# Groups of four edge chunks from two tiles instead of one, in the scatter pass and the attention of a two-layer graph network

## The chip, the cores and the metric

The kernel runs on one core of one Trainium2 chip. The metric is the device time of one execution in microseconds (us). Three runs of the kernel before gave 2647.36, 2647.99 and 2649.02 us, median 2647.99 us. The engines are named as in the profile: PE (TensorE; PEld is its weight load), DVE (VectorE), ACT (ScalarE), POOL (GpSimd), SP (SyncE, which only starts DMAs here).

## The reference, cut to what matters

There are 3125 nodes with 256 features and 50000 edges (src, dst), sorted by dst. Two layers follow each other, and each is a graph step and a mixture of experts. The change touches the edge work of both graph steps.

```
# layer 0, graph step: weighted sum over edges, then a dense update
gathered = edge_val[:, None] * x[edge_col]
e1 = segment_sum(gathered, edge_row)
out = (x - e1 * (learnable_diag + 1)) @ weight + bias

# layer 1, graph step: attention over the edges that end in a node, 8 heads of 32
alpha = <h[src], a_src> + <h[dst], a_dst> + sum(relu(edge_attr @ edge_W.T + edge_b) * h[dst])
alpha = leaky_relu(alpha, 0.2)
ex    = exp(alpha - segment_max(alpha, dst)[dst])
attn  = ex / segment_sum(ex, dst)[dst]
out   = segment_sum(h[src] * attn, dst) + bias
```

In layer 0 the edge's source here is `dst` and its target `src`, since the call passes (src, dst) as (row, col). So the pass over the edges sorted by dst makes messages from the node dst, and they are then summed by src.

## The kernel before

The 3125 nodes are 25 tiles of 128. The edges lie sorted by dst, so the edges of one tile are a stretch of them. Work on edges goes in groups of G = 4 chunks of 128 edges (GE = 512). A group belongs to one tile, so that one-hot matrices of 128 by 128 can pick or sum the tile's nodes by matmul; each tile's stretch is rounded up to whole groups, which makes NG = 122 groups. Four groups (BG) form a batch; there are 31 batches (the loops' `t`, with `j` the place in the batch).

`plan_edges` counts the edges per tile and derives for each group its tile (`gb`), its first edge (`starts`) and the offset of its nodes (`buckets`), in two copies: index 0 for the order by src, index 1 for the order by dst (`window_columns`, `window_rows`). Then `order_edges` sorts.

`message_rows` is the scatter pass. Per group SP loads 512 records (`load`), DVE builds one-hot matrices, PE turns them and multiplies them with the node rows of the group's tile (`products`), DVE scales the result, and POOL writes the 512 rows to DRAM with four indirect DMAs (line 839), each row to the place that it has in the order by src. The one-hot matrices are also stored in `etab` for later. After it, still in `message_rows`, the groups of the order by src are loaded and summed (lines 633 to 743).

`attention` runs over the same groups again in 122 + 10 steps. SP loads a group's matrices from `etab`; POOL gathers the rows h[src] with four indirect DMAs a group (line 1975), limited by buffers (`rows`, 12 slots) and by `s_prod`. The other three engines each run one written-out loop over steps s, in order, and meet by semaphores. In step s:

- PE: `offsets(s)` (line 2007), `encoders(s+1)` (line 1988, into the one buffer p_z), `destinations(s+1)` (line 1998), and last `sums(s-7)` (line 2045), which sums the finished messages of a group seven steps back into p_acc. At j = 0 and 1 come `line`, `tops` and `edge_tops` for the maxima of the batch before.
- ACT: `encodings(s+1)` (line 2075), which reads p_z; `own_tile(s+2)` (line 2081), a copy of the tile's node values; at j = 0, 1, 2 `copy_back`, `falls`, `exponents`; `weights(s-7)` (2090), `widen(s-6)` (2097), and last `keep_total(s-9)` (line 2113), which copies the running total of the group to its tile in `acc`.
- DVE: `products(s)` (lines 2163, 2165); at j = 0, 1, 2 `segments`, `maxima`, `differences` for the batch before; `messages(s-7)` (line 2212), `gathered(s-8)` (line 2229; at the first group of a batch lines 2223 and 2226), and after the last group of a batch `alphas` (lines 2174 to 2178).

`gathered(g)` adds the sum of group g in PSUM to the running total. Two total buffers alternate, so it waits until the total of group g-2 has been copied by ACT:

```
                if g >= 2:
                    dve.wait_ge(s_kept, g - 1)
```

`sums(g)` waits for the messages of its group and, as two p_acc buffers alternate, for `gathered(g-2)`.

Of the kernel before, what the change touches and what calls it, by code (L numbers as in the profile page):

```python
# [11 lines left out]
P = 128  # L12
N = 3125
C = 256
# [7 lines left out]
NG = (E + NT * (GE - 1)) // GE  # L22
H, D = 8, 32
# [9 lines left out]
NB = (NG + BG - 1) // BG  # L33
BC = BG * G
# [96 lines left out]
def window_columns(link, V, cst, total_ps, w, wide):  # L131
# [5 lines left out]
    total, ti, groups, ends, base, cmp, at, start = (  # L137
        w[m] for m in ("total", "ti", "groups", "ends", "base", "cmp", "at", "start"))
    ip = cst["ip"][:, 0:1]
    link(V.tensor_copy(total[:], total_ps[:, 0:K]))  # L140
    link(V.tensor_scalar(ti[:], total[:], float(GE - 1), None, ALU.add))
    link(V.tensor_scalar(ti[:], ti[:], GE.bit_length() - 1, None, ALU.arith_shift_right))
# [5 lines left out]
    link(V.scalar_tensor_tensor(base[:], groups[:], -float(GE), base[:], ALU.mult, ALU.add))  # L148
    link(V.tensor_scalar(cmp[:], ends[:], ip, None, ALU.is_le))
# [5 lines left out]
    link(V.scalar_tensor_tensor(start[:], ip, float(GE), start[:], ALU.mult, ALU.add))  # L155
# [4 lines left out]
def window_rows(link, V, row_ps, bucket, starti, gb):  # L160


    link(V.tensor_copy(gb, row_ps[0:1, 0:NG]))
    link(V.tensor_scalar(starti, row_ps[32:33, P:P + NG], float(E), None, ALU.min))
    link(V.tensor_scalar(bucket[:], row_ps[:, 0:NG], -float(P), None, ALU.mult))


def plan_edges(nc, a, A, cst, ek, rec1, tab1, mtab, mask, seen, buckets, starts, gbs, ewz, x, s_x, mean, scale, unsorted, dump):
# [10 lines left out]
    wide = [a.sb(f"wide{k}", [P, 2, P]) for k in range(2)]  # L179
# [15 lines left out]
    with nc.Block() as block:  # L195
# [53 lines left out]
        def _(dve):  # L249
# [41 lines left out]
            window_columns(link, V, cst, total_ps[0], w, wide[0]).then_inc(s_wide, 1)  # L291
            dve.wait_ge(s_sums, 2)
            dve.wait_ge(s_wide, 1)
            window_columns(link, V, cst, total_ps[1], w, wide[1]).then_inc(s_wide, 1)
            for k in range(2):
                dve.wait_ge(s_row, k + 1)
                window_rows(link, V, row_ps[k], buckets[k], starts[k], gbs[k][0:1, :])
# [6 lines left out]
        def _(pe):  # L304
# [17 lines left out]
            for k in range(2):  # L322
                pe.wait_ge(s_wide, k + 1)
                for m in range(2):
                    last = nc.tensor.transpose(row_ps[k][:, m * P:m * P + NG], wide[k][0:NG, m, :], cst["ident"][0:NG, 0:NG])
                last.then_inc(s_row, 1)
# [125 lines left out]
def message_rows(nc, a, A, cst, n, tab1, starts, buckets, gbs, dump, mtab, etab, segtab, ix1, penn, wts, s_w1, s_wts,  # L452
# [15 lines left out]
    ix, low = a.sb("ix", [P, NG, G], I32), a.sb("low", [P, BG, G])  # L468
# [21 lines left out]
    def groups(t):  # L490
        return range(t * BG, min(t * BG + BG, NG))
# [5 lines left out]
    def landed(eng):  # L497
        for s in range(RS):
            eng.wait_ge(s_free[s], 16 * G * ((NG - s + RS - 1) // RS))

    with nc.Block() as block:

        @block.sync
        def _(sp):
            def load(g):
                at = sp.value_load(starti[0:1, g:g + 1], min_val=0, max_val=E)
# [3 lines left out]
                if g >= 8:  # L510
                    sp.wait_ge(s_tile[g % 8], 16 * (g // 8))
                sp.dma_start(sorted1[:, g % SR, :], tab1[bass.ds(at, GE), :].rearrange("(p q) r -> p (q r)",
                                                                                 p=P)).then_inc(s_tile[g % 8], 16)
# [21 lines left out]
            for g in range(NG):  # L535
                if g + 9 < NG:
                    load(g + 9)
# [13 lines left out]
            for k in range(ES):  # L551
                sp.wait_ge(s_store[k], 16 * ((NG - k + ES - 1) // ES))
# [4 lines left out]
        def _(dve):  # L557
            link, V = Chain(dve, s_chain), nc.vector

            def records(t):  # L560

                gs = groups(t)
                for g in gs:
                    dve.wait_ge(s_tile[g % 8], 16 * (g // 8 + 1))
                at = slice(gs[0] % SR, gs[0] % SR + len(gs))
                place, real, pos = rows[:, at, :, 1], rows[:, at, :, 5], rows[:, at, :, 7]
                V.tensor_tensor(place, place, bc(nbucket[:, gs[0]:gs[-1] + 1], 2, G), ALU.add).then_inc(s_place, 1)
# [95 lines left out]
            for g in range(NG):  # L663
                t = g // BG
                if g + 2 < NG:
# [8 lines left out]
                if g % BG == 3 or g == NG - 1:  # L674
# [1677 lines left out]
```

## Time and profile before

| what | value |
|---|---|
| median of 3 runs | 2647.99 us |
| profiled execution | 2649.56 us |
| its span, first to last instruction | 2647.8 us |
| scatter pass, first to last indirect DMA issue of line 839 | 111.6 to 749.9 us |
| attention, first gather to last copy of a total | 1520.5 to 2195.0 us |
| mean granted TensorE clock | 0.88 of full speed |

The profiled execution is 1.57 us longer than the median, and 1.8 us of it lie outside the span. Busy shares of the whole span say little, since the two edge stages and the expert stages have different limits; the stages are read one by one below.

### The profile page before, as it was taken

Reading aid. Unit: us, or ns where it says so; the run is one execution under the profiler, and the core shown is the slowest. Engines: PE = TensorE matmul, PEld = TensorE weight load, DVE = VectorE, ACT = ScalarE, POOL = GpSimd, SP = SyncE. Lnnn points to the kernel's source line nnn. Section 1 sums busy time; section 2 is a strip of 40 time slices with the busy share of each in tenths; the row PEclk is TensorE's granted clock in tenths of the full one; section 3 lists DMA queues with packets and bytes.
Section 4 is the critical chain, followed back from the end, with each engine's and each line's share of the span. In section 5 each row is a group of like instructions: output and inputs, shape, how many; then the busy total and the mean of one; then the engine's idle time right before and its main releaser. Section 6 shows DMA issues by size and latency. Waiting matters only on the chain. (4 is left out here: it accounts for less than half of the span.)

```text
span 2647.8 us, 41403 instructions
## 1 busy us (share of the span) xinstructions
PE 1944.1 (73%) x12602; PEld 1495.4 (56%) x12602; DVE 1659.6 (63%) x3327; ACT 917.8 (35%) x2309; POOL 1299.4 (49%) x1284
## 2 busy tenths in 40 slices
PE   3366666666359987399952478888888887987997
PEld 1245454544247776299941256666666662327997
DVE  7555555555247768755549679999999996113222
ACT  7333333332100002033323545555555543332332
POOL 0377777777720000055542577777777750003332
PEclk9678788877779999599985699999999998998999
DMA  3255554544478862522242155555555536101111
GB/s 79 101 183 190 190 175 167 177 168 162 148 257 283 291 223 84 169 73 71 72 135 77 38 178 161 161 160 158 164 160 163 162 114 212 43 5 45 54 52 29
DMA packets 193702, 366.17 MB, mean 138 GB/s; under 512 B 51473, under 2 KB 103410, under 8 KB 193103
## 3 DMA queue, kind: packets, MB, share of 16 engines
q1 hardware_dynamic: 135514, 203.86, 24.0%
q0 software_dynamic: 57696, 159.65, 19.4%
q8 instruction: 106, 1.74, 0.3%
q14 instruction: 112, 0.92, 0.1%
q10 hardware_dynamic: 274, 0.00, 0.0%
HBM read 233.16 MB, written 131.16 MB: 138 GB/s over the span
## 5 line engine op out<-in xcount | busy, mean ns | idle before, releaser
L1975 POOL DMA_INDIRECT att_rows<-hdram,top_ix x488 | 499.2, 1023 | 149.9 <-issue 146.5
L839 POOL DMA_INDIRECT mtab<-first_w,msgs_ix x308 | 309.1, 1004 | 93.9 <-issue 89.9
L708 PE MATMUL msgs_p_m<-nodes_n,msgs_hott 128*128 x976 | 320.7, 486 | 38.4 <-issue 30.6
L2045 PE MATMUL att_p_acc<-att_msg,att_hot 128*128 128x264 f32 x976 | 254.9, 407 | 77.5 <-ACT att_msg L2090 55.2
L708 PEld LDWEIGHTS msgs_p_m<-nodes_n,msgs_hott 128*128 128x128 f32 x976 | 224.4, 242 | 91.6 <-issue 53.8
L1141 POOL IOTA route_column<- 128x50 f32 (+1 forms) x2 | 0.3, 172 | 526.7 <-ACTq L1137 526.7
L2045 PEld LDWEIGHTS att_p_acc<-att_msg,att_hot 128*128 128x128 f32 x976 | 180.6, 195 | 121.5 <-DVE att_msg L2212 58.5
L1370 PE MATMUL exp_y<-exp_own,exp_ht 128*128 128x256 f32 x1032 | 239.0, 380 | 2.4 <-issue 2.4
L2075 ACT ACTIVATE att_enc<-att_p_z 128x1024 f32<-128x1024 f32 x122 | 124.8, 1023 | 298.9 <-PE att_p_z L1988 298.9
L839 POOL DMA_INDIRECT mtab<-msgs_rw,msgs_ix x180 | 181.7, 1010 | 72.7 <-issue 51.2
L1370 PEld LDWEIGHTS exp_y<-exp_own,exp_ht 128*128 128x128 f32 x1032 | 188.7, 190 | 24.6 <-issue 3.1
L607 DVE TENSOR_TENSOR first_w<-msgs_p_m,msgs_sorted 128x1024 f32<-128x1024 f32 x77 | 94.3, 1225 | 153.8 <-PE msgs_p_m L708 148.6
L1393 ACT COPY exp_xt<-exp_turned 128x256 f32<-128x256 f32 x97 | 36.1, 372 | 358.8 <-PE exp_turned L1349 358.8
L2163 DVE TENSOR_TENSOR att_enc<-att_enc,att_p_h 128x1024 f32<-128x1024 f32 x122 | 148.7, 1219 | 13.0 <-PE att_p_h L1998 9.9
L2165 DVE TENSOR_REDUCE att_al<-att_enc 128x32 f32<-128x1024 f32 x122 | 148.8, 1220 | 4.2
L2212 DVE TENSOR_TENSOR att_msg<-att_rows,att_ex 128x1024 f32<-128x1024 f32 x122 | 149.0, 1222 | 1.1
L1305 DVE COPY exp_own<-ffn_w 128x2048 f32 x32 | 39.3, 1227 | 172.7 <-PE exp_y L1370 170.8
L743 PE MATMUL msgs_p_m<-first_w,msgs_hott 128*128 128x256 f32 x616 | 143.1, 386 | 1.2 <-issue 0.3
L772 ACT CAST msgs_hott<-msgs_p_hot 128x512 f32<-128x512 bf16 x122 | 71.4, 585 | 179.5 <-PE msgs_p_hot L698 174.2
L1360 PEld LDWEIGHTS exp_hidden<-exp_xt,exp_own 128*128 128x128 f32 x1040 | 127.7, 194 | 4.4 <-issue 1.1
L743 PEld LDWEIGHTS msgs_p_m<-first_w,msgs_hott 128*128 128x128 f32 x616 | 111.0, 190 | 32.1 <-issue 17.6
L1360 PE MATMUL exp_hidden<-exp_xt,exp_own 128*128 128x128 f32 x1040 | 128.0, 277 | 1.0 <-DVE exp_own L1297 1.0
(391 smaller groups left out, 4015.3 us busy)
## 6 DMA issues: line engine op xcount, KB each, us to landing
first_w<-mtab SPq DMA_DIRECT2D x77, 520.0 KB, 4.6
etab<-msgs_et SPq DMA_DIRECT2D x122, 288.0 KB, 2.2
att_hz<-etab SPq DMA_DIRECT2D x122, 288.0 KB, 3.0
msgs_rw<-mtab SPq DMA_DIRECT2D x45, 520.0 KB, 4.8
first_w<-in_L_ffn_w SPq DMA_DIRECT2D x16, 512.0 KB, 4.9
ffn0x_w<-in_L_ffn_w SPq DMA_DIRECT2D x16, 512.0 KB
ffn_w<-in_L_ffn_Wd SPq DMA_DIRECT2D x8, 1024.0 KB, 12.3
att_rows<-hdram,top_ix POOLq DMA_INDIRECT x488
```

What stands on the lines that cost most here:

```text
L607: V.tensor_tensor(rw[g % RS][:, :, 0:C], p_m[g % 2][:], bc(rows[:, g % SR, :, 6], 2, C), ALU.mult).then_inc(s_rw, 1)
L708: last = T.matmul(p_m[g % 2][:, q, :], hott[g % 2][:, q, :], node, start=True, stop=True)
L743: last = T.matmul(p_m[g % 2][:, 0, :], hott[g % 2][:, q, :], rw[g % RS][:, q, 0:C], start=(q == 0), stop=(q == G - 1))
L839: nc.gpsimd.indirect_dma_start(mtab, bass.IndirectOffsetOnAxis(ap=ix[:, g, q:q + 1], axis=0), rw[g % RS][:, q, :], None).then_inc(s_free[g ...
L1360: last = T.matmul(hidden[t % 2][:, f * P:(f + 1) * P], own1[:, k, f * P:(f + 1) * P], xt[t % 2][:, k * P:(k + 1) * P], start=(k == 0), sto ...
L1370: last = T.matmul(y[t % 2][:, 0:C], ht[t % 2][:, f, :], own2[:, f, :], start=(f == 0), stop=(f == FC - 1))
L1975: nc.gpsimd.indirect_dma_start(rows[:, g % RS, q, :], None, hdram, bass.IndirectOffsetOnAxis(ap=ix1[:, g, q:q + 1], axis=0)).then_inc(s_ro ...
L2045: last = T.matmul(p_acc[g % 2][:, 0:HW], hot[g % 2][:, q, :], msg[g % 2][:, q, :], start=(q == 0), stop=(q == G - 1))
L2075: S.activation(enc[g % 2][:], p_z[:], ACT.Relu).then_inc(s_enc, 1)
L2163: V.tensor_tensor(e[:], e[:], p_h[:], ALU.mult).then_inc(s_prod, 1)
L2165: V.tensor_reduce(al[t % 2][:, j * G:(j + 1) * G, :].rearrange("p q h -> p (q h)"), e[:].rearrange("p q (h d) -> p (q h) d", h=H), AX, ALU ...
L2212: V.tensor_tensor(msg[g % 2][:].rearrange("p q (h d) -> p q h d", d=D + 1)[:, :, :, 0:D], rows[:, g % RS, :, 0:C].rearrange("p q (h d) -> ...
```

## The change

A group keeps four chunks, but it is now made of GU = 2 units of 256 edges (UE), and each unit has a tile of its own. Each tile's stretch is rounded up to whole units: NU = 220 units, NUG = 110 groups and 28 batches. What was done once for a group's tile is done for each unit: SP starts two loads of records, PE's `products` reads two tiles, ACT makes two copies of node values (`own_tiles`, four node buffers in place of two), PE's `sums` closes a sum for each unit (two p_acc buffers, now alternating by unit), DVE adds two running totals (`gathered(u)`), ACT keeps two (`keep_totals`). The maxima of a batch are taken over eight units in place of four groups, and the table that says which units share a tile is made for each batch in place of once. On DVE the totals stand in front of `messages`. The matrices from `etab` have 9 slots in place of 10. The order by src, with its 122 groups, keeps its groups; the plan makes its tables with a shared helper, and the longer table by units in two pieces.

```
+UE, GU, UQ = 2 * P, 2, G // 2
+NU = (E + NT * (UE - 1)) // UE
+NUG = (NU + GU - 1) // GU
...
@@ plan_edges, DVE: a third set of columns, for units 128 to 219
+            window_ends(link, V, total_ps[1], w, UE)
+            window_columns(link, V, cst, w, UE, cst["ip"][:, 0:1], wide[1]).then_inc(s_wide, 1)
+            dve.wait_ge(s_wide, 2)
+            window_columns(link, V, cst, w, UE, later[:, 0:1], wide[2]).then_inc(s_wide, 1)
...
@@ message_rows, SP
             def load(g):
-                at = sp.value_load(starti[0:1, g:g + 1], min_val=0, max_val=E)
...
-                sp.dma_start(sorted1[:, g % SR, :], tab1[bass.ds(at, GE), :].rearrange("(p q) r -> p (q r)",
-                                                                                 p=P)).then_inc(s_tile[g % 8], 16)
+                for u in range(GU):
+                    at = sp.value_load(starti[0:1, g * GU + u:g * GU + u + 1], min_val=0, max_val=E)
+                    sp.dma_start(sorted1[:, g % SR, u * UQ * 8:(u + 1) * UQ * 8],
+                                 tab1[bass.ds(at, UE), :].rearrange("(p q) r -> p (q r)", p=P)).then_inc(s_tile[g % 8], 16)
...
@@ message_rows, PE
             def products(g):
-                b = pe.value_load(gb[0:1, g:g + 1], min_val=0, max_val=NT - 1)
-                node = n[:, bass.ds(b, 1), :].rearrange("p a c -> p (a c)")
+                node = []
+                for u in range(GU):
+                    b = pe.value_load(gb[0:1, g * GU + u:g * GU + u + 1], min_val=0, max_val=NT - 1)
+                    node.append(n[:, bass.ds(b, 1), :].rearrange("p a c -> p (a c)"))
...
@@ message_rows, POOL
-            for g in range(NG):
+            for g in range(NUG):
...
@@ attention, PE, sums
-                if g >= 2:
-                    pe.wait_ge(s_add, g - 1)
-                for q in range(G):
-                    last = T.matmul(p_acc[g % 2][:, 0:HW], hot[g % 2][:, q, :], msg[g % 2][:, q, :],
-                                    start=(q == 0), stop=(q == G - 1))
-                last.then_inc(s_acc, 1)
+                for u in range(g * GU, (g + 1) * GU):
+                    if u >= 2:
+                        pe.wait_ge(s_add, u - 1)
+                    for r in range(UQ):
+                        q = u % GU * UQ + r
+                        last = T.matmul(p_acc[u % 2][:, 0:HW], hot[g % 2][:, q, :], msg[g % 2][:, q, :],
+                                        start=(r == 0), stop=(r == UQ - 1))
+                    last.then_inc(s_acc, 1)
...
@@ attention, ACT
+            def own_tiles(g):
+                for u in range(g * GU, (g + 1) * GU):
+                    b = act.value_load(gb[0:1, u:u + 1], min_val=0, max_val=NT - 1)
+                    if g >= 2:
+                        act.wait_ge(s_adst, g - 1)
+                    S.copy(node[u % NS].rearrange("p k c -> p (k c)"),
+                           hparts[:, bass.ds(b, 1), :, :].rearrange("p a k c -> p (a k c)")).then_inc(s_node, 1)
...
+            def keep_totals(g):
+                for u in range(g * GU, (g + 1) * GU):
+                    b = act.value_load(gb[0:1, u:u + 1], min_val=0, max_val=NT - 1)
+                    act.wait_ge(s_add, u + 1)
+                    if u:
+                        act.wait_ge(s_kept, u)
+                    S.copy(acc[:, bass.ds(b, 1), :].rearrange("p a c -> p (a c)"), total[u % 2][:]).then_inc(s_kept, 1)
...
-                if 0 <= s - LAG - 2 < NG:
-                    keep_total(s - LAG - 2)
+                if 0 <= s - LAG - 2 < NUG:
+                    keep_totals(s - LAG - 2)
...
@@ attention, DVE
+                link(V.tensor_tensor(apart[0][:, 0:n, 0:n + 1], bc(past, 1, n), bc(known, 2, n + 1), ALU.is_equal))
+                link(V.tensor_scalar(apart[1][:, 0:n, 0:n + 1], apart[0][:, 0:n, 0:n + 1], -1.0, 2.0 * BIG, ALU.add, ALU.mult))
...
-            def gathered(g):
-                t, j = g // BG, g % BG
-                last, to = total[(g + 1) % 2], total[g % 2]
-                if g >= 2:
-                    dve.wait_ge(s_kept, g - 1)
+            def gathered(u):
+                t, j = u // BU, u % BU
+                last, to = total[(u + 1) % 2], total[u % 2]
+                if u >= 2:
+                    dve.wait_ge(s_kept, u - 1)
...
-                if 0 <= s - LAG < NG:
-                    messages(s - LAG)
-                if 0 <= s - LAG - 1 < NG:
-                    gathered(s - LAG - 1)
+                if 0 <= s - LAG - 1 < NUG:
+                    for u in range((s - LAG - 1) * GU, (s - LAG) * GU):
+                        gathered(u)
+                if 0 <= s - LAG < NUG:
+                    messages(s - LAG)
```

In the listings of the order, an instruction's semaphores carry the names of the stage that used them first. In the attention `order_free0` is s_z, `order_free1` s_enc, `place_chain` s_h, `place_count` s_prod, `place_sums` s_red, `place_fill` s_adst, `msgs_free10` s_dif, `msgs_free6` s_acc, `msgs_free9` s_ex, `msgs_free5` s_add and `msgs_free2` s_kept.

DVE in a step with j = 2 in the middle of the attention, before (lines 2163 and 2165 are `products`, 2204 `differences`, 2212 `messages`, 2229 `gathered`):

```order
L2163 TENSOR_TENSOR att_enc0<-att_enc0,att_p_h 128x1024 [waits order_free1,place_chain,msgs_free5]
L2165 TENSOR_REDUCE att_al1<-att_enc0 128x32 [waits place_count]
L2204 TENSOR_TENSOR att_al0<-att_al0,att_p_top 128x128 [waits msgs_store0]
L2212 TENSOR_TENSOR att_msg1<-att_rows,att_ex1 128x32x32 [waits msgs_free6,msgs_free9]
L2229 SCALAR_TENSOR_TENSOR att_total0<-att_total1,plan_bucket1,att_p_acc0 128x264 [waits msgs_free6,msgs_free2]
```

and the same step now (2252 is `gathered`, 2235 `messages`):

```order
L2183 TENSOR_TENSOR att_enc0<-att_enc0,att_p_h 128x1024 [waits order_free1,place_chain]
L2185 TENSOR_REDUCE att_al0<-att_enc0 128x32 [waits place_count]
L2227 TENSOR_TENSOR att_al1<-att_al1,att_p_top 128x128 [waits msgs_store0]
L2252 SCALAR_TENSOR_TENSOR att_total0<-att_total1,plan_bucket1,att_p_acc0 128x264 [waits msgs_free6,msgs_free2]
L2252 SCALAR_TENSOR_TENSOR att_total1<-att_total0,plan_bucket1,att_p_acc1 128x264 [waits msgs_free6,msgs_free2,msgs_free5]
L2235 TENSOR_TENSOR att_msg1<-att_rows,att_ex0 128x32x32 [waits msgs_free6,msgs_free9,msgs_free5]
```

There are two totals in place of one, each with a wait for s_kept, and the messages now stand behind them.

ACT in a step with j = 2, before (2075 `encodings`, 2081 `own_tile`, 2118 `exponents`, 2090 `weights`, 2097 `widen`, 2113 `keep_total`; the ISA rows hold the loaded register and the waits of the copy behind them):

```order
L2075 ACTIVATE att_enc1<-att_p_z 128x1024 [waits place_sums,order_free0]
L2081 ISA [waits place_fill]
L2081 COPY wts_wn<-heads_parts 128x792
L2118 ACTIVATE att_ex0<-att_al0 128x128 [waits msgs_free10]
L2090 COPY att_msg1<-att_ex1 128x32 [waits msgs_free6]
L2097 CAST att_hot0<-att_hz8 128x512 [waits msgs_free6,msgs_bias]
L2113 ISA [waits msgs_free2,msgs_free5]
L2113 COPY sum_acc<-att_total1 128x264
```

and now (2099 `encodings`, 2106 `own_tiles`, 2144 `exponents`, 2115 `weights`, 2122 `widen`, 2139 `keep_totals`):

```order
L2099 ACTIVATE att_enc1<-att_p_z 128x1024 [waits place_sums,order_free0]
L2106 COPY wts_wn<-heads_parts 128x792
L2106 COPY wts_logits<-heads_parts 128x792
L2144 ACTIVATE att_ex0<-att_al0 128x128 [waits msgs_free10]
L2115 COPY att_msg1<-att_ex1 128x32 [waits msgs_free6]
L2122 CAST att_hot0<-att_hz2 128x512 [waits msgs_free6,msgs_rows5]
L2139 ISA [waits msgs_free2,msgs_free5]
L2139 COPY sum_acc<-att_total0 128x264
L2139 COPY sum_acc<-att_total1 128x264
```

The step has two copies of node values and two copies of totals in place of one each; the copies of totals are still the last thing in it.

## Rows read from the trace of the kernel before

**Rows 1.** Page, its head.
```profile
span 2647.8 us, 41403 instructions
```
**Rows 2.** Windows: stretch, length, busy of PE, PEld, DVE, ACT, POOL, granted clock, DMA.
```profile
111.00:751.00 640.00, 383.36 (x2107) 289.92 (x2106) 328.79 (x784) 189.57 (x482) 490.81 (x488) 0.77 0.50 172
1570.00:2168.00 598.00, 495.74 (x4775) 383.11 (x4773) 553.12 (x815) 317.55 (x643) 461.30 (x449) 0.99 0.56 160
```
**Rows 3.** Indirect DMAs on POOL: durations, first and last start; busy, mean | idle before.
```profile
L839 POOL DMA_INDIRECT mtab<-msgs_rw,msgs_ix x180: 965/969/1483, 111.6 to 749.9; - x180
L1975 POOL DMA_INDIRECT att_rows<-hdram,top_ix x488 | 499.2, 1023 | 149.9 <-issue 146.5 <-DVE att_enc L2163 1.5 <-POOLq L1446 1.5
```
**Rows 4.** Waits, attention from 1560 to 2160: us in total, times, longest.
```profile
ACT att_enc L2075 <- PE att_p_z L1988: 280.8, 112, 8.1
```
**Rows 5.** Timeline of one step of the attention: start, duration, engine, line.
```profile
1815.39 2.02 PE L2045 MATMUL att_p_acc<-att_msg,att_hot 128*128 128x264 f32 x8 [1.09 <-ACT att_msg L2090]
1817.25 0.45 PE L2007 MATMUL att_p_adst<-wts_logits,att_hz 128*128 128x8 bf16 x12
1818.18 1.02 ACT L2075 ACTIVATE att_enc<-att_p_z 128x1024 f32<-128x1024 f32 x1 [2.24 <-PE att_p_z L1988]
1818.35 0.48 DVE L2229 SCALAR_TENSOR_TENSOR att_total<-att_total,plan_bucket,att_p_acc 128x264 f32<-128x264 f32 x1
1820.35 2.02 PE L2045 MATMUL att_p_acc<-att_msg,att_hot 128*128 128x264 f32 x8 [0.89 <-ACT att_msg L2090]
1820.48 0.41 ACT L2113 COPY sum_acc<-att_total 128x264 f32 x1
```
**Rows 6.** Timelines: two node copies in a row; messages and the sum behind them.
```profile
1520.95 0.85 ACT L2081 COPY wts_wn<-heads_parts 128x792 bf16 x1 [1.52 <-issue]
1521.71 0.85 ACT L2081 COPY wts_logits<-heads_parts 128x792 bf16 x1
...
1808.93 1.23 DVE L2212 TENSOR_TENSOR att_msg<-att_rows,att_ex 128x1024 f32<-128x1024 f32 x1
1810.21 2.05 PE L2045 MATMUL att_p_acc<-att_msg,att_hot 128*128 128x264 f32 x8 [0.70 <-ACT att_hot L2097]
```
**Rows 7.** Timeline at the attention's end: totals on DVE and their copies on ACT.
```profile
2192.15 0.43 DVE L2226 TENSOR_TENSOR att_total<-att_total,att_p_acc 128x264 f32<-128x264 f32 x1
2192.70 0.41 ACT L2113 COPY sum_acc<-att_total 128x264 f32 x1 [0.58 <-DVE att_total L2226]
2194.61 0.41 ACT L2113 COPY sum_acc<-att_total 128x264 f32 x1 [1.51 <-DVE att_total L2229]
```
**Rows 8.** Windows around a pause of PE, columns as in rows 2.
```profile
1538.00:1542.00 4.00, 0.16 (x2) 0.00 (x0) 0.12 (x1) 0.00 (x0) 2.99 (x4) 1.00 0.40 106
1542.00:1546.00 4.00, 3.06 (x24) 1.95 (x25) 3.56 (x6) 1.52 (x2) 3.09 (x4) 0.66 0.37 102
```
**Rows 9.** Timeline at the lower clock: a pause, offsets to encodings, one group's sums.
```profile
1542.94 0.33 PE L2014 MATMUL att_p_top<-top_ident,att_al 128*128 128x128 f32 x1 [4.78 <-DVE att_al L2178]
1543.11 0.46 PE L2007 MATMUL att_p_adst<-wts_wn,att_hz 128*128 128x8 bf16 x12
1544.48 1.02 ACT L2075 ACTIVATE att_enc<-att_p_z 128x1024 f32<-128x1024 f32 x1 [6.66 <-PE att_p_z L1988]
2183.89 9.98 PE L2045 MATMUL att_p_acc<-att_msg,att_hot 128*128 128x264 f32 x32 [0.52 <-DVE att_msg L2212]
2187.87 0.62 ACT L2097 CAST att_hot<-att_hz 128x512 f32<-128x512 bf16 x1 [2.96 <-PE att_p_acc L2045]
```
**Rows 10.** Timeline: offsets of step 9; then groups by line: busy, mean ns.
```profile
1570.35 0.45 PE L2007 MATMUL att_p_adst<-wts_logits,att_hz 128*128 128x8 bf16 x12
...
L2118 ACT ACTIVATE att_ex<-att_al 128x128 f32<-128x128 f32 x30 | 9.3, 311 | 1.4 <-DVE att_al L2204 1.4
L2223 DVE TENSOR_TENSOR att_total<-att_total,att_fall 128x264 f32<-128x264 f32 x31 | 13.2, 424 | 0.0
L2194 DVE TENSOR_TENSOR att_spread<-att_tops,att_apart 128x160 f32<-128x160 bf16 x30 | 13.3, 443 | 1.0
```

## What the time will be, and why

> **What bounds the kernel now.** I read the span first [rows 1], then the windows of the two edge stages [rows 2], then the indirect DMAs [rows 3], the waits [rows 4], and last the timeline of single steps [rows 5 to 7].
>
> The scatter pass is bound by POOL. Its 488 indirect DMAs start from 111.6 to 749.9 us [rows 3], one every 638.3 / 487 = 1.311 us, a group every 5.24 us. PE and DVE are busy for 383 and 329 of 640 us [rows 2] and have room.
>
> In the attention POOL's 488 gathers take 499.2 us and the idle time before them 149.9 us [rows 3], together 649.1 us, which is its whole stretch: 1.330 us a gather, 5.32 us a group. But two more things run at nearly the same pace. DVE is busy for 553 of 598 us [rows 2]. And PE and ACT form a loop: ACT waits 112 times, 280.8 us in all, for p_z [rows 4], because PE makes p_z for step s only after the sums of step s-1, and those sums wait for ACT's `weights` of the same step ("<-ACT att_msg L2090" [rows 5]). One turn of this loop, from one start of line 2045 to the next, is 1820.35 - 1815.39 = 4.96 us [rows 5]. So POOL's bound can only be cashed in the attention if that loop stays where it is. The reader should look for what a step hands to itself.
>
> **Scatter pass.** 12 groups fewer, 48 indirect DMAs at 1.311 us: -62.9 us [rows 3]. SP starts a second load for each group and PE reads a second tile number; both engines have room beside POOL's 5.24 us, PE 257 of 640 us [rows 2], so I price them at nothing. If the second read held PE up enough to bind, up to the whole 62.9 us would be lost. The longer plan (about ten more short DVE instructions) runs before a sort that DVE doesn't take part in; I take 0, at most 3 us. The stretch that sums by src keeps its 122 groups.
>
> **Attention, the loop that the change closes.** Before, `gathered(g)` in DVE's step s = g + 8 needs the copy of total g-2, which ACT makes in its step g + 7: one step earlier. Now DVE's step s adds the units of group s-8 and needs both totals of group s-9 copied. ACT's `keep_totals(s-9)` is the last work of its step s. And DVE puts these totals in front of `messages(s-7)`. So within one step everything stands in a row:
>
> sums (PE, s-1) -> offsets, encoders (PE, s) -> encodings, two node copies, weights, widen, keep (ACT, s) -> two totals, messages (DVE, s) -> sums (PE, s).
>
> Nothing in this row can run ahead: each engine is in order, ACT's first instruction of a step waits for PE's encoders, which stand behind the sums, which wait for the messages. I add it up at the pace of rows 5, from the start of line 2045:
>
> - To the start of ACT's encodings: 1818.18 - 1815.39 = 2.79 us; to the start of `keep`, 1820.48 - 1818.18 = 2.30 us; the copy itself 0.41 us [rows 5]. Together 5.50 us.
> - The second node copy on ACT: two in a row start 0.76 us apart [rows 6].
> - ACT's signal to DVE: a handover between these two took 2192.70 - 2192.58 = 0.12 us the other way [rows 7]; I take the same.
> - Two totals on DVE, 0.48 us each [rows 5], with their gaps 1.00 us. The second total's copy on ACT lies beside the first addition.
> - Messages to the start of the sums: 1810.21 - 1808.93 = 1.28 us [rows 6].
>
> Sum 8.66 us. Once in a batch come `copy_back`, `falls` and `exponents` on ACT, which I put at no more than the 0.31 us of exponents each, and line 2223 on DVE with 0.42 us [rows 10]: at most 1.35 us in four steps, some of it overlapped, so 0.30 us a step. That makes 8.96 us a step where the stage now has 5.32. The new work on the maxima (160 elements in the spread become 576) lies in the time that DVE then waits for ACT, and POOL is no longer late at all.
>
> **The clock.** PE is busy for 495.7 us in 598 us, that is 112 groups of 5.32 us [rows 2], 4.4 us a group. In a step of 8.96 us it therefore pauses for over 4.5 us, mostly in one piece, before every burst of sums. In this trace a pause of 4.78 us [rows 9] was followed by a stretch at 0.66 of full clock, after 1.00 in the stretch of the pause [rows 8], that is mostly at the lower level of 1.2 GHz; and the scatter pass, where PE is busy for 60% of the time, has 0.77 on average [rows 2]. So I expect most bursts to begin at 1.2 GHz. The price is in the trace: the sums of one group from 2183.89 to ACT's release at 2187.87 took 3.98 us [rows 9] in place of 2.02 [rows 5], +1.96 us. From offsets to encodings it is 1544.48 - 1543.11 = 1.37 us [rows 9] in place of 0.93 [rows 5], +0.44 us, in about half of the steps, since the clock can rise within the burst. I let 85 of 100 steps begin low: 0.85 x (1.96 + 0.22) = 1.85 us. A step is then 10.8 us. The bounds are 0 and 2.40 us, steps of 8.96 and 11.36 us.
>
> The Trainium skill, "TensorE: Matmul & The Clock Gate", section "HAM oscillation — how this bites in real kernels", describes a loop in which short bursts of matmuls alternate with waits, and in which every burst starts throttled. By that rule alone all steps would pay, and the total would come out near the upper bound below; rows 8 and 9 agree as far as single pauses go, but no row here shows a regular beat of this kind.
>
> **The sum.** Steps 9 to 108 turn in the full loop: 100 x 10.8 = 1080 us. Before them the stage runs from 1520.5 [rows 3] to 1570.35 [rows 10], 49.9 us, as now. Behind them come 9 steps without encoders, where the loop is sums (2.0 to 4.0 us), widen and keep (about 1.0), the handover, totals and messages (2.4): 5.4 to 7.4 us, taken as 6.4, 58 us. Together 1188 us. Before it was 1520.5 to 2194.61 + 0.41 = 2195.0 [rows 3, 7], 674.5 us. So the attention gains +513.5 us, the scatter pass gives -62.9 us, and the profiled execution's 2649.56 us become 3100.2 us. The median of the runs shown is 1.57 us less, which makes 3099 us.
>
> **Rivals.**
> - *The loop closes, but PE's clock stays up* (chance 0.18). For it: in the attention now the clock is 0.99 [rows 2], and `tops` and `edge_tops` break two pauses in four. Against: rows 8 and 9. Time: 50 + 896 + 49 = 995 us, +320 - 63, total about 2905 us.
> - *The loop closes, all bursts run low, or the scatter pass gives little back* (0.12). 50 + 1136 + 67 = 1253 us, +578 - 63: about 3163 us; with half of the scatter's gain lost 3195 us.
> - *The copies of totals don't hold DVE up, and only work is added* (0.08), the one case that is faster. It decides if ACT reaches `keep_totals` before DVE needs it, as before. Then the old loop of 4.96 us grows by the second node copy to 5.72 us, with 0.2 us of once-a-batch work to about 5.9; DVE has 4.94 us a group now (553 / 112 [rows 2]), plus 0.5 for the second total and under 0.4 for larger maxima (the spread at 0.44 us for 160 elements [rows 10], at most twice to three times that for 576, once in four steps), also about 5.8. 50 + 590 + 27 = 667 us, -7 - 63, total about 2577 us. Against it: the waits as written and as they stand in the order, where s_kept is waited for by both totals, in front of the messages.
> - *The change doesn't shorten the scatter pass at all*: then 63 us more on each case; contained in the second rival.
>
> **Chances.** The forecast, 3040 to 3150 us, has 0.62; with the rivals' 0.18, 0.12 and 0.08 that is the whole. The range 2890 to 3180 us leaves out the faster case and the far end of the second. What a measurement of this kernel can tell from no change is about 0.2%, 5 us. Slower by more: 0.91; faster by more: 0.08; within: 0.01, since no case lies there.
>
> **What will show it.** Right: in the attention DVE waits in each step, mostly in front of `gathered`, for ACT's copies of totals (over 3 us a step; now it never waits there); ACT's longest wait stays p_z; POOL waits for DVE; steps are 9 to 11 us apart; the granted clock of the stage falls from 0.99 to between 0.6 and 0.8, and line 2045's matmuls become longer; the scatter pass ends about 63 us sooner after its start, with POOL still gapless. Wrong: if DVE's wait for ACT's copies is not there, the main step has failed; if it is there and the clock is near 1.0, only the price of the bursts has; if the scatter pass has gaps on POOL in front of line 839's successor, its producers bind.

## The result, and the profile after

The changed kernel takes 3147.27 us (median; 3132.07 to 3150.7) beside 2648.23 us (2642.76 to 2652.97) for the kernel before: a ratio of 1.1867, 95% interval 1.1843 to 1.1892, about 499 us more. The prediction was 3099 us with a range of 2890 to 3180.

From the page of the kernel after: head, granted clock in 40 slices, then groups by line (busy, mean ns | idle before them, and what ended it). They answer to [rows 1, 3].

```profile
span 3143.9 us, 41678 instructions
...
PEclk9677776778999699956877787787778777798999
...
L2069 PE MATMUL att_p_acc<-att_msg,att_hot 128*128 128x264 f32 x880 | 406.6, 641 | 437.1 <-DVE att_msg L2235 437.1
L1997 POOL DMA_INDIRECT att_rows<-hdram,top_ix x440 | 423.9, 963 | 683.8 <-issue 681.5
L2252 DVE SCALAR_TENSOR_TENSOR att_total<-att_total,plan_bucket,att_p_acc 128x264 f32<-128x264 f32 x192 | 93.9, 489 | 394.0 <-ACT sum_acc L2139 379.8
```

POOL's gathers filled the attention before; now POOL is idle in front of them for longer than it is busy with them. The profile books this idle time under "issue", so it doesn't name the forecast wait for DVE. The timeline shows it indirectly: between 1560 and 2590 us POOL had 94 pauses of over 1.5 us, and each ended 0.77 to 1.08 us after DVE had finished line 2183 of a step, the product that `s_prod` counts. DVE waits for ACT's copies of totals, for which it never waited before; this is the line of the kernel before:

```profile
L2229 DVE SCALAR_TENSOR_TENSOR att_total<-att_total,plan_bucket,att_p_acc 128x264 f32<-128x264 f32 x91 | 43.9, 483 | 5.5 <-PE att_p_acc L2045 5.5
```

Windows of the scatter pass and of the attention's steps, columns as in [rows 2]:

```profile
112.00:720.00 608.00, 369.18 (x1898) 276.14 (x1896) 295.87 (x706) 169.97 (x433) 431.38 (x440) 0.75 0.48 164
1541.00:2600.00 1059.00, 623.61 (x4164) 451.62 (x4164) 577.13 (x858) 390.79 (x760) 385.55 (x402) 0.77 0.30 81
```

The granted clock of the attention fell from 0.99 to 0.77. In steps 9 to 107 no group's sums took less than 3.41 us, so every burst of sums ran in large part at the lower level of 1.2 GHz. The Trainium skill, "TensorE: Matmul & The Clock Gate", section "HAM oscillation — how this bites in real kernels", describes short bursts of matmuls that alternate with waits and start throttled each time. The rows after agree: the clock is 0.77, and the sums of a group take 3.53 us where they took 2.02 [rows 5].

Waits of the attention (1560 to 2590 us: us in total, times, longest), which answer to [rows 4]:

```profile
ACT att_enc L2099 <- PE att_p_z L2010: 632.4, 95, 7.3
PE att_p_acc L2069 <- DVE att_msg L2235: 387.3, 95, 4.9
DVE att_total L2252 <- ACT sum_acc L2139: 339.6, 82, 6.3
DVE att_total L2246 <- ACT sum_acc L2139: 89.4, 24, 4.0
```

Each of the three engines waits for the next: ACT for PE, PE for DVE, DVE for ACT. That is a closed ring, and the timeline of one step shows it in order (start, duration, engine, line; it answers to [rows 5]):

```profile
1999.93 1.02 ACT L2099 ACTIVATE att_enc<-att_p_z 128x1024 f32<-128x1024 f32 x1 [6.19 <-PE att_p_z L2010]
2000.85 0.84 ACT L2106 COPY wts_gabe<-heads_parts 128x792 bf16 x1
2001.59 0.85 ACT L2106 COPY att_node<-heads_parts 128x792 bf16 x1
2002.35 0.25 ACT L2115 COPY att_msg<-att_ex 128x32 f32<-128x32 f32 x1
2002.98 0.41 ACT L2139 COPY sum_acc<-att_total 128x264 f32 x1
2003.43 0.49 DVE L2252 SCALAR_TENSOR_TENSOR att_total<-att_total,plan_bucket,att_p_acc 128x264 f32<-128x264 f32 x1 [5.46 <-ACT sum_acc L2139]
2004.07 0.49 DVE L2252 SCALAR_TENSOR_TENSOR att_total<-att_total,plan_bucket,att_p_acc 128x264 f32<-128x264 f32 x1 [0.15 <-ACT sum_acc L2139]
2004.59 1.22 DVE L2235 TENSOR_TENSOR att_msg<-att_rows,att_ex 128x1024 f32<-128x1024 f32 x1
2005.87 3.53 PE L2069 MATMUL att_p_acc<-att_msg,att_hot 128*128 128x264 f32 x8 [4.66 <-DVE att_msg L2235]
2010.28 1.02 ACT L2099 ACTIVATE att_enc<-att_p_z 128x1024 f32<-128x1024 f32 x1 [6.30 <-PE att_p_z L2010]
```

ACT makes the encodings, two node copies, weights, widen and the copy; 0.45 us after the copy's start DVE adds both totals and makes the messages; then PE sums, at the lower clock, and makes the next encoders. Over the whole stage, the messages of steps 9 and 108 and the last copy of a total:

```profile
1550.72 1.22 DVE L2235 TENSOR_TENSOR att_msg<-att_rows,att_ex 128x1024 f32<-128x1024 f32 x1
...
2621.45 1.23 DVE L2235 TENSOR_TENSOR att_msg<-att_rows,att_ex 128x1024 f32<-128x1024 f32 x1
...
2690.06 0.41 ACT L2139 COPY sum_acc<-att_total 128x264 f32 x1 [1.38 <-DVE att_total L2252]
```

(2621.45 - 1550.72) / 99 = 10.82 us a step. The attention runs from its first gather at 1491.1 us to 2690.5, 1199.4 us where it took 674.5: +524.9. The scatter pass, by line 860 (first and last start, then what ended POOL's idle time, us and times), answers to [rows 3]:

```profile
L860 POOL DMA_INDIRECT mtab<-first_w,msgs_ix x280: 963/969/1434, 135.2 to 719.5; - x140
L860 POOL DMA_INDIRECT mtab<-msgs_rw,msgs_ix x160: 963/969/1383, 112.5 to 678.6; - x160
...
  ACT msgs_rw L817: 35.1, 16
  ACT first_w L817: 34.8, 23
```

The same two waits in the kernel before:

```profile
  ACT msgs_rw L796: 18.7, 3
  ACT first_w L796: 2.7, 9
```

The pass is 607.0 us from first to last start where it was 638.3: -31.3, half of what was forecast. POOL now waits for ACT's small copies for 70 us, where it waited 21 us before. +524.9 and -31.3 are 493.6 of the 496.1 us by which the span grew; the other 2.5 lie in the stretches before, between and behind.

### The profile page after: what moved, and what is told of

Read it like the earlier page. It is cut to its first block and busy times, and to the rows that moved or that the text cites. A ratio compares the mean times of both kernels' runs of the same rounds, so it can differ in the third digit from the quotient of the medians.

```text
span 3143.9 us, 41678 instructions
## 1 busy us (share of the span) xinstructions
PE 2085.5 (66%) x11884; PEld 1567.4 (50%) x11884; DVE 1674.4 (53%) x3335; ACT 990.5 (32%) x2412; POOL 1165.2 (37%) x1188
## 5 line engine op out<-in xcount | busy, mean ns | idle before, releaser
L2069 PE MATMUL att_p_acc<-att_msg,att_hot 128*128 128x264 f32 x880 | 406.6, 641 | 437.1 <-DVE att_msg L2235 437.1
L1997 POOL DMA_INDIRECT att_rows<-hdram,top_ix x440 | 423.9, 963 | 683.8 <-issue 681.5
L2069 PEld LDWEIGHTS att_p_acc<-att_msg,att_hot 128*128 128x128 f32 x880 | 267.7, 318 | 526.3 <-DVE att_msg L2235 460.1
L2099 ACT ACTIVATE att_enc<-att_p_z 128x1024 f32<-128x1024 f32 x110 | 112.6, 1023 | 682.0 <-PE att_p_z L2010 682.0
L860 POOL DMA_INDIRECT mtab<-first_w,msgs_ix x280 | 274.4, 980 | 114.2 <-issue 73.4
L2252 DVE SCALAR_TENSOR_TENSOR att_total<-att_total,plan_bucket,att_p_acc 128x264 f32<-128x264 f32 x192 | 93.9, 489 | 394.0 <-ACT sum_acc L2139 379.8
L729 PEld LDWEIGHTS msgs_p_m<-nodes_n,msgs_hott 128*128 128x128 f32 x880 | 215.2, 257 | 141.4 <-issue 103.5
L860 POOL DMA_INDIRECT mtab<-msgs_rw,msgs_ix x160 | 157.5, 984 | 80.7 <-issue 43.5
L2183 DVE TENSOR_TENSOR att_enc<-att_enc,att_p_h 128x1024 f32<-128x1024 f32 x110 | 133.6, 1214 | 9.2 <-PE att_p_h L2020 9.2
L2235 DVE TENSOR_TENSOR att_msg<-att_rows,att_ex 128x1024 f32<-128x1024 f32 x110 | 134.7, 1224 | 3.7
L2185 DVE TENSOR_REDUCE att_al<-att_enc 128x32 f32<-128x1024 f32 x110 | 134.2, 1220 | 3.8
```

Source lines behind the costliest of these rows:

```text
L729: last = T.matmul(p_m[g % 2][:, q, :], hott[g % 2][:, q, :], node[q // UQ], start=True, stop=True)
L860: nc.gpsimd.indirect_dma_start(mtab, bass.IndirectOffsetOnAxis(ap=ix[:, g, q:q + 1], axis=0), rw[g % RS][:, q, :], None).then_inc(s_free[g ...
L1997: nc.gpsimd.indirect_dma_start(rows[:, g % RS, q, :], None, hdram, bass.IndirectOffsetOnAxis(ap=ix1[:, g, q:q + 1], axis=0)).then_inc(s_ro ...
L2069: last = T.matmul(p_acc[u % 2][:, 0:HW], hot[g % 2][:, q, :], msg[g % 2][:, q, :], start=(r == 0), stop=(r == UQ - 1))
L2099: S.activation(enc[g % 2][:], p_z[:], ACT.Relu).then_inc(s_enc, 1)
L2183: V.tensor_tensor(e[:], e[:], p_h[:], ALU.mult).then_inc(s_prod, 1)
```

## Experiments

Each is the kernel after with the edit shown, unless it says otherwise. The kernel before, beside them on the same chips, took 2650 to 2652 us; ratios are to it, with 95% intervals.

**1. The copy of totals first in ACT's step.** This opens the ring at its keep link.

```
  (ACT, first thing in its step s)
+ if 0 <= s - LAG - 2 < NUG:
+     keep_totals(s - LAG - 2)
  (ACT, end of its step s)
- if 0 <= s - LAG - 2 < NUG:
-     keep_totals(s - LAG - 2)
```

> The changed kernel with one move: ACT's copies of the totals of group s-9 stand first in its step s, in place of last. No work is added or taken away. Theory (a loop closed through the copies of totals, step of 10.6 us now): the copies are done while PE still sums, so the totals on DVE no longer wait, the loop shrinks to PE, encodings, two node copies and weights, about 5.9 us a step, DVE about the same; the attention falls from 1199 us to about 670 us, the clock in it goes back above 0.95, the scatter pass stays at 608 us; total about 2620 us (2590 to 2670). Rival (the stage is longer because of the added work on ACT and DVE, copies and totals twice): nothing changes, 3100 to 3150 us. Rival (PE's lower clock sets the pace by itself): at most a few per cent off 3147 us.

Measured: 2720.84 us (2715.17 to 2735.91), ratio 1.0262 (1.0239 to 1.0286). Window of its attention, columns as above:

```profile
1600.00:2100.00 500.00, 352.74 (x3180) 268.98 (x3178) 436.59 (x652) 299.66 (x577) 323.86 (x304) 0.95 0.47 130
```

The copies of totals: durations, first and last start:

```profile
L2139 ACT COPY sum_acc<-att_total x220: 407/412/425, 1557.6 to 2280.1; 128x264 f32 x110
```

The attention shrinks to 772.8 us, 427 us less, by two lines that do the same work at another place, and the clock returns to 0.95 with it. The ring through `keep_totals` is thus the main cause. The time still misses my 2590 to 2670 us. The stage is 98 us longer than in the kernel before: a step takes (2227.72 - 1565.37) / 99 = 6.7 us, by the messages of steps 9 and 108, not the 5.9 I had set for an open ring. And the scatter pass did not stay at 608 us: in this trace, of the longest of the five runs, it takes 736.1 - 112.0 = 624.1 us.

**2. Messages back in front of the totals on DVE.** The other order that the change made.

```
  (DVE, step s)
+ if 0 <= s - LAG < NUG:
+     messages(s - LAG)
  ... gathered ...
- if 0 <= s - LAG < NUG:
-     messages(s - LAG)
```

> The changed kernel with DVE's messages back in front of the two totals, all else as changed. Theory (the loop is closed by the wait for the copies of totals in the same step; the order only decides whether the messages lie in it): the sums then wait for the totals in place of the messages, so the 1.28 us of messages leave the loop and nothing else: steps of about 9.4 us in place of 10.6, total about 3020 us (2970 to 3070). Rival (the order of totals and messages is the cause): steps of about 6 us, total about 2620 us.

Measured: 2889.76 us, 1.0898 (1.0873 to 1.0924). The attention takes 937.4 us, 262 less than after, and I had expected about 120. A step is 8.4 us long. PE's sums now wait for a total of the group before, which DVE adds in the same step:

```profile
L2069 PE MATMUL att_p_acc<-att_msg,att_hot 128*128 128x264 f32 x880 | 333.4, 544 | 219.2 <-DVE att_total L2252 180.7 <-DVE att_total L2249 37.7 <-DVE att_msg L2235 0.8
```

So the ring stays closed, but messages leave it, and the clock comes back in part (0.81 between 1600 and 2100 us, sums 544 ns each in place of 641). Of the 2.4 us by which a step is shorter, 1.28 are the messages and about 8 x 97 ns = 0.78 the faster sums; the rest was not separated. The order on DVE is a second cause; by itself it closes nothing, as experiment 1 shows, which keeps it.

**3 and 4. Bfloat16 matmuls that compute nothing needed, in PE's pause**, 24 and then 64 a step, so that the ring stays and only the clock changes.

```
+ if s > LAG:
+     pe.wait_ge(s_enc, s + 2)
+     for i in range(64):        # 24 in the first of the two
+         T.matmul(p_z[:, 0, 0:P], identb, identb, start=True, stop=True)
```

> The changed kernel with 24 added matmuls of 128x128 bf16 (results unused, into the p_z buffer once ACT has read it) behind PE's destinations of each step, where PE pauses now. They test what the clock is worth in the loop. Theory (about 1.7 to 1.9 us of each step is PE at its lower clock after the pause): the granted clock of the attention rises from 0.77 to above 0.95, the sums of a group fall from 3.5-3.9 us to 2.0 us, steps from 10.6 to about 9.0 us, total about 2970 us (2940 to 3020), though PE has more to do. Rival (the low clock is a symptom and costs nothing on the path, or the added matmuls only delay the sums): 3147 us or more.

> The changed kernel with 64 added matmuls a step behind PE's destinations, in place of the 24 of filled, which took 1.5 us and left pauses of 3 us (clock 0.83 in the stage, 54 us gained). Theory (the low clock after the pause is worth 1.6 to 1.9 us a step): they take 3.6 us and leave a pause of about 1 us; the clock in the attention rises above 0.95, the sums fall to 2.0 us, steps to 8.9 to 9.2 us, total about 2990 us (2950 to 3040), although PE works more. Rival (the clock is worth only what filled showed): 3090 us or more, since the added matmuls can't help further.

Measured: 3093.45 us, 1.1667 (1.1645 to 1.1688), and 3080.09 us, 1.1623 (1.1603 to 1.1643). Both miss their expectation by far. The 24 took only 1.5 us a step and the clock stayed low. With 64 the mean clock is 0.92, but the time falls by no more than 67 us. First windows of the stage and of three consecutive steps, and the sums of these steps in the timeline:

```profile
1600.00:2100.00 500.00, 415.08 (x5204) 361.57 (x5252) 286.20 (x425) 199.71 (x386) 189.40 (x199) 0.92 0.31 86
2000.00:2024.00 24.00, 20.73 (x278) 18.43 (x279) 14.14 (x19) 9.49 (x21) 7.56 (x8) 1.00 0.31 88
```

```profile
2003.61 2.05 PE L2069 MATMUL att_p_acc<-att_msg,att_hot 128*128 128x264 f32 x8 [0.67 <-DVE att_msg L2239]
2012.57 2.05 PE L2069 MATMUL att_p_acc<-att_msg,att_hot 128*128 128x264 f32 x8 [1.29 <-DVE att_msg L2239]
2021.32 2.05 PE L2069 MATMUL att_p_acc<-att_msg,att_hot 128*128 128x264 f32 x8 [1.09 <-DVE att_msg L2239]
```

These steps take 8.96 and 8.75 us at a clock of 1.00. The first has `exponents` in it; the second has none of the once-a-batch work, and its 8.75 stands beside the prediction's 8.66 for the bare ring.

The starts in the timeline of the whole stage show what the clock is worth and why the total gained so little. A batch has four kinds of step, here counted from the start of one step's messages to the next, as means of 24 or 25 steps, after and with 64 matmuls: 10.73 and 8.96, 10.73 and 8.79, 11.15 and 11.94, 10.65 and 10.84 us. In the first three the way from the sums to the next encodings, which lies on PE, falls from 4.60, 4.75 and 4.80 us to 2.82, 2.82 and 2.93, so the lower clock costs 1.8 to 1.9 us in each of them. In the third this is lost again behind it: ACT's `copy_back` waits for PE's turned maxima, which stand behind the 64 matmuls, and the ring waits with it. In the fourth the sums follow that longer pause and run at the lower clock as before. The mean step falls from 10.82 to 10.12 us, 0.70 x 99 = 69 us.

```profile
ACT att_back L2131 <- PE att_p_top L2042: 29.8, 12, 2.5
```

**5. Four buffers for totals.** Another way to open the ring, with ACT's and DVE's order as in the kernel after (one buffer of `att_hz` fewer makes the room).

```
- total = [... for s in two]        + total = [... for s in range(4)]
- if u >= 2: dve.wait_ge(s_kept, u - 1)
+ if u >= 4: dve.wait_ge(s_kept, u - 3)
- RS, SE, NS = 12, 9, 2 * GU        + RS, SE, NS = 12, 8, 2 * GU
  ... (and `total` is indexed modulo 4 in place of 2)
```

> The changed kernel with four buffers for the running totals in place of two, so that a total waits for the copy of the one four units before, a step earlier; ACT's copies stay last in its step, DVE's order stays. To make room the matrices from etab have 8 slots in place of 9. Theory (the wait for the copies of the same step closes the loop): as keep_early, about 2720 us (2690 to 2760), DVE's wait for ACT's copies gone. Rival (what keep_early changed was the place of the copies on ACT, not the wait): 3050 us or more.

Measured: 2749.41 us, 1.037 (1.034 to 1.04). By the copies of totals, the attention ran from 1499.1 to 2295.8 us, 796.7:

```profile
L2139 ACT COPY sum_acc<-att_total x220: 406/412/422, 1557.0 to 2295.4; 128x264 f32 x110
```

The copies stand last in ACT's step here, and the ring is open all the same. To be closed it needs both, the copy at the step's end and a wait that reaches back one group only; where one of the two is taken away it opens, to attentions within 24 us of each other. In this run PE also waits 68 us between 1600 and 2100 for `att_hz`, which has the one buffer fewer.

**6. PE reads the tile numbers of group g+1 behind the products of group g**, on top of experiment 1.

```
- def products(g):
-     node = []  ... value_load twice ...
+ def own_nodes(g):  ... value_load twice ...  return node
+ def products(g, node):
...
  products(g, node)
+ if g + 1 < NUG:
+     node = own_nodes(g + 1)
```

> keep_early, and in the scatter pass PE reads the two tile numbers of group g+1 right behind the matmuls of group g, in place of right in front of its own. It tests why the scatter pass gave 31 us in place of 63. Theory (the second register read holds PE up by about 0.8 us a group in front of its products, and the producers now bind): the reads run while the matmuls before them are busy, POOL's waits for ACT's record numbers (70 us now) go, the scatter pass falls from 608 to about 578 us, and the total is about 30 us below keep_early. Rival (SP's second load of records a group, or POOL itself, holds the pass): scatter stays at 608 us and the total equals keep_early.

Measured: 2687.6 us (2686.41 to 2688.43), 1.0135 (1.012 to 1.0151), 33 us less than experiment 1 by the medians. Its indirect DMAs:

```profile
L866 POOL DMA_INDIRECT mtab<-first_w,msgs_ix x280: 965/969/1481, 132.8 to 684.0; - x140
L866 POOL DMA_INDIRECT mtab<-msgs_rw,msgs_ix x160: 965/969/1485, 112.2 to 648.4; - x160
```

PE's weight loads in front of the products (busy, mean ns | idle before them), first of this kernel, then of the kernel after:

```profile
L732 PEld LDWEIGHTS msgs_p_m<-nodes_n,msgs_hott 128*128 128x128 f32 x880 | 203.6, 243 | 37.4 <-issue 1.5
```

```profile
L729 PEld LDWEIGHTS msgs_p_m<-nodes_n,msgs_hott 128*128 128x128 f32 x880 | 215.2, 257 | 141.4 <-issue 103.5
```

The pass is 571.8 us, 66.5 less than before: POOL bounds again at 571.8 / 439 = 1.302 us a DMA, and all of the forecast saving is there. 103.5 us of issue in 110 groups, 0.94 us a group, become 1.5 us in all. The products themselves, first of the kernel after, then of this one:

```profile
L729 PE MATMUL msgs_p_m<-nodes_n,msgs_hott 128*128 x880 | 311.9, 516 | 89.3 <-issue 41.3 <-ACT msgs_hott L793 24.8 <-DVE first_w L626 13.8
L732 PE MATMUL msgs_p_m<-nodes_n,msgs_hott 128*128 x880 | 288.9, 486 | 1.0 <-ACT msgs_hott L799 0.9
```

**7. The kernel before with a second, unused read of a tile number in each group.**

```
  (PE, in front of the products)
+ b = pe.value_load(gb[0:1, g:g + 1], min_val=0, max_val=NT - 1)
```

> The kernel before with one more read of the tile number on PE in front of the products of each group of the scatter pass, otherwise as before. It doubles the suspected cost of the change there. Theory (a second read holds PE up by 0.8 us a group, the producers then need about 5.5 us a group and bind in place of POOL's 5.24): the scatter pass grows from 638 to about 670 us, total +25 to +40 us, with POOL waiting for ACT's record numbers. Rival (the second load on SP, or the smaller units, made the pass lose its gain): no change, 2650 us.

Measured: 2688.1 us (2670.19 to 2691.78), 1.0149 (1.0135 to 1.0164), +38 us without any other change. Its indirect DMAs:

```profile
L840 POOL DMA_INDIRECT mtab<-msgs_rw,msgs_ix x180: 964/970/1394, 112.3 to 770.0; - x180
```

The same loads, first of this kernel, then of the unchanged kernel before:

```profile
L709 PEld LDWEIGHTS msgs_p_m<-nodes_n,msgs_hott 128*128 128x128 f32 x976 | 227.6, 245 | 156.3 <-issue 117.1
```

```profile
L708 PEld LDWEIGHTS msgs_p_m<-nodes_n,msgs_hott 128*128 128x128 f32 x976 | 224.4, 242 | 91.6 <-issue 53.8
```

Issue time in front of the products is 53.8 / 122 = 0.44 us a group with one read, 117.1 / 122 = 0.96 with two: the second read costs 0.52 us. The profiled execution was the shortest of the five, with a pass 19.4 us longer than before; no trace shows the +38 of the median.

**8 and 9. What bounds the opened ring.** On top of experiment 6, first ACT's `weights` and `widen` in front of its node copies; then also DVE's `maxima` behind `messages`, PE's `edge_tops` behind the sums, and `falls` and `exponents` at the end of ACT's step.

```
  (ACT, step s)                      (second edit)
- if s + 2 < NUG: own_tiles(s + 2)   - falls, exponents in front of weights
  weights, widen                     + falls, exponents last in the step
+ if s + 2 < NUG: own_tiles(s + 2)   DVE: maxima behind messages; PE: edge_tops behind sums
```

> early_read, and in the attention ACT's weights and widen stand in front of its two node copies, which the sums don't need. It tests what makes the step 7.0 us in keep_early and early_read, where 5.9 us was expected. Theory A (the loop PE, encodings, node copies, weights, sums still binds): 1.5 us leave the loop, steps of 6.3 us or less, set by DVE; total 2687 - 70 = about 2620 us (2600 to 2650). Theory B (DVE binds: two totals a group and the larger maxima, with PE late behind it in the steps with maxima): little changes, 2660 to 2690 us.

> weights_first, and the maxima of a batch no longer stand in front of the messages in their step: on DVE they come behind the messages, on PE the edge maxima behind the sums, on ACT falls and exponents at the end of their steps. Theory B (DVE binds in the steps with maxima, 3.5 us of them, and PE and its clock suffer): steps come down to DVE's work, about 6.1 us; attention about 700 us, total about 2610 us (2590 to 2640). Theory A (the loop over ACT bound, and weights_first has opened it): no difference to weights_first.

Measured: 2639.74 us (2638.33 to 2647.19), 0.9967 (0.9955 to 0.9979), then 2618.61 us (2617.68 to 2619.81), 0.9883 (0.9868 to 0.9897). With the first, the attention is 731.6 us, 44 less than in experiment 6, and PE's sums wait for DVE's messages, no longer for ACT's weights, which held them for 64.5 us in experiment 6 (1600 to 2100 us):

```profile
PE att_p_acc L2075 <- DVE att_msg L2241: 74.2, 65, 1.8
```

With the second it is 708.0 us, in this window:

```profile
1600.00:2100.00 500.00, 381.54 (x3439) 286.01 (x3500) 477.80 (x723) 334.27 (x640) 374.82 (x333) 0.95 0.50 142
```

DVE is busy for 477.8 of 500 us, so its own work is now the bound. In this window it makes the products of 82 groups, 5.8 us of work a group; the kernel before makes 94 in 460.8 us, 4.9 a group. Of the 0.9 us more, 0.5 are the second total and 0.3 the larger maxima (the spread and its reduction). For 110 and 122 groups that is 641 us in place of 598: even with the ring open the change has more DVE work in this stage than it saves. The version beats both kernels, by 1.2% against the kernel before, but by its scatter pass alone (-66.5 us); the attention is still 33 us longer than the 674.5 of the kernel before.

## Why the prediction was right, and where it was not

- **The ring.** Right, link by link. As means over 99 steps after, messages to sums took 1.28 us (forecast 1.28), encodings to the first copy of a total 3.16 (3.06), that copy to the next messages 1.69 (1.53), and the once-a-batch work, forecast at 0.30 a step, is within these. At full clock the bare ring took 8.75 us (forecast 8.66, experiment 4), and moving the copy of totals or letting the wait reach back further opens the ring (experiments 1 and 5).
- **The clock.** Right in kind, and right in size in part by luck. Sums to the next encodings took 4.69 us where [rows 5] have 2.79, so the lower clock cost 1.90 us a step, forecast 1.85. But I had let 85 of 100 steps pay 2.18. Every step paid, and less: from messages to the next encodings all 99 took 5.48 us or more, where full pace gives 1.28 + 2.79 = 4.07. The two errors offset each other, which is why 10.8 us a step was forecast and 10.82 measured. Experiment 4 gives the same price, 1.8 to 1.9 us.
- **The rest of the attention.** The head took 1545.03 - 1491.1 = 53.9 us (49.9 forecast). The tail's steps were (2684.1 - 2621.45) / 8 = 7.8 us apart by the starts of messages, where I took 6.4. Together with the loop +524.9 us in place of +513.5.
- **The scatter pass, the step that failed.** "I price them at nothing", of PE's second tile number: that took 31.6 of the forecast 62.9 us in the profiled execution. I compared busy times (257 of 640 us) and concluded that PE had room. But the read stands between the end of one group's products and the start of the next, in a row with ACT's turned copy, PE's products, DVE's messages and ACT's copy of the first part, which delivers to POOL. The producers come late by the 0.52 us more in this row, and probably also by the slower products (516 ns each where they took 486, and 486 again in experiment 6); how much is the read and how much the slower products was not separated. The named sign, gaps on POOL in front of line 860, is there; experiments 6 and 7 show the read as the cause from both sides. The size is less certain than the cause: experiments 1 to 5 leave the scatter pass as it is after, and in the six traces it took 602.5 to 624.1 us, longest where the granted clock was lowest (0.76 and 0.72 between 112 and 640 us). So 27 to 49 us of the saving were lost, and 31.6 is one execution of these. The 31.6 us and the attention's 11.4 are most of the 48 us between forecast and result.
- **A wrong assumption that cost nothing here.** For the rival with an open ring I took the old loop plus its added parts, 5.9 us. The open ring ran at 6.7 (experiment 1). PE, ACT and DVE wait for each other in turn there, and experiments 8 and 9 show which parts stood in that row: weights behind node copies, and the maxima in front of messages.

## What to carry to other kernels

Where a change makes one buffer's release nearer by a step, write down the row of engines from that release back to itself before pricing anything: if it closes within one step, the step is the sum of all its parts, and no engine's busy share tells of it. An instruction that only reads a register is priced by what stands behind it on its engine, not by the engine's room; put it behind the work that hides it. Fewer groups save the engine that pays by the group, here POOL, and not the engine to which each group brings new work, here DVE with its second total: ask which one will bind next.

## What the runs showed of the hardware

A read of a number into a register on PE, in front of matmuls that use it, showed as about 0.5 us of issue time a group (experiment 7), and as nothing when it was issued behind the previous group's matmuls (experiment 6: 1.5 us in 110 groups). Matmuls put into PE's pauses did not buy back the lower clock cheaply: 24 small ones a step took 1.5 us and left the sums at 562 ns each (641 without, 452 in experiment 1), 64 brought them to 472 ns and the stage's clock to 0.92. Three steps in four then had PE's part of the ring at full pace (2.8 to 2.9 us where it took 4.6 to 4.8), yet the kernel gained 67 us of 499, since in every fourth step other work on PE came behind the added matmuls (experiment 4).
